# Projecting k and v on 64 gathered frequency rows a head instead of all 1025

**Trace summary.** How to read it: one execution, slowest core, us unless ns; L and a number is a source line. 1 busy time by engine, 2 the same in 40 slices (tenths; PEclk the granted TensorE clock), 3 DMA queues, 4 the chain that set the end, 5 groups by cost and what they waited for, 6 DMA issues and landing times.

```text
span 2991.9 us, 35747 instructions; the slowest of 8 cores (2988.5 to 2991.9 us)
## 1 busy us (share of the span) xinstructions
PE 2847.4 (95%) x14288; PEld 1380.3 (46%) x14288; DVE 1038.8 (35%) x1408; ACT 523.5 (17%) x588; POOL 120.8 (4%) x299
## 2 busy tenths in 40 slices
PE   1499999999999999999999999999999999999999
PEld 1255444444456444444445544444445644444444
DVE  4455462211246455211134546321124633112112
ACT  3232230011022232001003223101102221100110
POOL 3100020000000021000000002000000000000000
PEclk9999999999999999999999999999999999999999
DMA  9998866431432274442342245343244213233212
GB/s 179 158 142 124 191 185 191 116 95 57 134 110 85 57 225 147 117 113 75 82 136 87 78 144 191 106 123 96 70 114 130 85 42 126 73 101 106 78 43 102
DMA packets 154866, 345.11 MB, mean 115 GB/s; under 512 B 60432, under 2 KB 60560, under 8 KB 152848
## 3 DMA queue, kind: packets, MB, share of 16 engines
q1 hardware_dynamic: 132512, 261.02, 31.2%
q0 software_dynamic: 1456, 27.27, 7.5%
q10 hardware_dynamic: 20736, 54.54, 4.6%
HBM read 302.95 MB, written 81.79 MB: 129 GB/s over the span
## 4 chain that ended last, share of the span: by engine, by line
PE 93%; DVE 2%; DMA 2%; issue 1%; ACT 1%; another core or an unknown queue 1%; SPq 0%; POOL 0%; DVEq 0%; ACTq 0%; POOLq 0%
PE pw L647 44%; PE pw L662 22%; PE pw L430 7%; PE pw L469 4%; PE pw L530 4%; PE pw L434 4%; DMA rH<-x 1%; PE pw L665 1%; PE pw L619 1%; PE pw L512 1%; PE pw L497 1%; PE pw L445 1%; PE pw L556 0%; PE pw L626 0%
## 5 line engine op out<-in xcount | busy, mean ns | idle before, releaser
L647 PE MATMUL pw<-xnT,rS 128*128 128x512 bf16 x6144 | 1327.4, 379 | 0.0
L647 PEld LDWEIGHTS pw<-xnT,rS 128*128 128x128 bf16 x6144 | 601.2, 98 | 724.9
L662 PE MATMUL pw<-rW,rH 128*128 128x512 bf16 x3072 | 673.5, 379 | 14.0 <-DVE rH L888 14.0
L888 DVE TENSOR_TENSOR rH<-pw,rH 128x1024 bf16<-128x1024 f32 x192 | 235.0, 1224 | 890.8 <-PE pw L647 889.4
L662 PEld LDWEIGHTS pw<-rW,rH 128*128 128x128 bf16 x3072 | 300.0, 98 | 378.3 <-issue 17.7
L1045 ACT ACTIVATE rH<-pw 128x1024 bf16<-128x1024 f32 x192 | 196.6, 1024 | 1326.3 <-PE pw L647 1326.2
L430 PE MATMUL pw<-rH,rW 128*128 128x342 bf16 x1536 | 340.0, 308 | 0.0
L904 DVE SCALAR_TENSOR_TENSOR rN<-pw,rN 128x1024 f32<-128x1024 f32 x64 | 78.4, 1224 | 549.5 <-PE pw L665 549.5
L434 PE MATMUL pw<-rH,rW 128*128 128x341 bf16 x768 | 236.9, 308 | 0.0
L430 PEld LDWEIGHTS pw<-rH,rW 128*128 128x128 bf16 x1536 | 145.5, 98 | 78.9 <-issue 2.3
L469 PE MATMUL pw<-rW,rH 128*128 128x512 bf16 x512 | 115.8, 379 | 1.3 <-DVE rH L827 1.3
(11 more groups left out here) (165 smaller groups left out, 1534.4 us busy)
## 6 DMA issues: line engine op xcount, KB each, us to landing
rS<-gu_s SPq DMA_DIRECT2D x192, 512.0 KB, 4.1
rN<-x SPq DMA_DIRECT2D x112, 512.0 KB, 4.9
out<-rN ACTq DMA_DIRECT2D x64, 512.0 KB, 2.6
rW<-wd_s SPq DMA_DIRECT2D x12, 2048.0 KB, 12.0
gu_s<-gu POOLq DMA_DIRECT2D x24, 512.0 KB, 11.4
xn_s<-rN ACTq DMA_DIRECT2D x48, 256.0 KB, 2.4
rH<-x SPq DMA_DIRECT2D x16, 512.0 KB, 9.6
rW<-Wq_s SPq DMA_DIRECT2D x4, 2048.0 KB, 15.0
```

What stands on the lines that cost most here:

```text
L647: m = t.matmul(pw[u.slot][:, HALF[eta]], gw[buf][:, g, dc, :], xnT[:, dc, at:at + 512], start=(dc == 0), stop=(dc == 7))
L662: t.matmul(pw[u.slot][:, HALF[eta]], hT[:, hc, i * 128:(i + 1) * 128], wd[:, hc, HALF[eta]], start=(hc == 0), stop=False)
L888: v.tensor_mul(hT[:, hc, :], pw[u.slot][:, :], hT[:, hc, :]) \
```

**Old kernel.**

| what | value |
|---|---|
| median time | 2993.43 us |
| time of the profiled execution | 2993.48 us |
| span in its profile (slowest of 8 cores) | 2991.9 us |
| TensorE matmul busy | 2847.4 us (95%), 14288 matmuls |
| VectorE busy | 1038.8 us (35%) |
| ScalarE busy | 523.5 us (17%) |
| GpSimd busy | 120.8 us (4%) |
| DMA | 345.11 MB, mean 115 GB/s |
| chain that ended last | PE 93%, DVE 2%, DMA 2% |

**Task.**

```python
q, k, v = proj(xn, Wq, bq), proj(xn, Wk, bk), proj(xn, Wv, bv)
q_freq, k_freq, v_freq = rfft(q), rfft(k), rfft(v)          # over time
q_energy = abs(q_freq).mean(-1)
_, idx = top_k(q_energy, 64)                                # per head
attn_score = (q_top.real * k_top.real).sum(-1) / sqrt(64)   # at idx only
attn = softmax(attn_score)
out_freq = broadcast(q_freq.mean(axis=2))                   # all 1025 frequencies
out_freq[idx] = attn * v_top.real
attn_out = irfft(out_freq) @ Wo + bo
ffn = (silu(xn @ Wg.T) * (xn @ Wu.T)) @ Wd.T                # int weights / 127
out = x + attn_out + ffn
```

**Patch.**

- Wq, Wk and Wv come as one tensor of 8 column chunks. q is projected at all frequencies as before; between its chunks the real spectrum is transposed on TensorE and stored to HBM as rows of 1152 (1024 channels, then one-hot marks for the biases).
- The rounds of the top 64 also take max_index. The indices go through an fp32 transpose, and GpSimd issues 8 indirect DMAs of 128 rows (two heads each) from the stored spectrum, and 8 more from a table of cosines.
- k, v and a second q are projected on the 8 x 128 gathered rows; scores and softmax run on 64 values a head; the output is Wo on the weighted rows (y), then 8 x 8 x 2 matmuls with the gathered cosines (oc).
- Gate and up steps 0 to 10 of j = 0 stand between these stages. LayerNorm and folding of the next element move to j = 1.
- At the start VectorE no longer waits for constants ahead of the first LayerNorm. GpSimd's queue casts the weights of q, k, v only after all tiles of x are in, then the 24 gate and up chunks (Wo after the eighth), then issues the first element's gathers, then casts Wd. In the first element the cast goes straight to SBUF, and a copy is stored.

```diff
 # TensorE
-            for c in range(8):
-                project(b, c, "Wk", "ka", "kb", 1)
...
-            for c in range(8):
-                project(b, c, "Wv", "va", "vb", 2)
...
-                over_heads(qk, ("sa", b), ("sb", b))
...
+                project_q(b, c)
+                spectrum_rows(b, c)
+            energies(b)
...
+            for hc in range(6):
+                gate_up(b, 0, hc)
+            t.wait_ge(idx_heads, b + 1)
...
+            for hc in range(6, 9):
+                gate_up(b, 0, hc)
+            t.wait_ge(xsel_ld, 16 * 8 * (b + 1))
+            chosen_turned(b, 0)
+            for i in range(8):
+                if i < 7:
+                    chosen_turned(b, i + 1)
+                chosen_qkv(b, i)
+            read_out("kv", b, 7)
+            u = begin("st", b)
+            t.transpose(pw[u.slot][0:8, 0:128], s_p[:], identf[:]).then_inc(full[u.slot], 1)
+            gate_up(b, 0, 9)
             t.wait_ge(attn_done, b + 1)
+            u = begin("at", b)
+            t.transpose(pw[u.slot][:, 0:8], s_h, identf[0:8, 0:8]).then_inc(full[u.slot], 1)
+            gate_up(b, 0, 10)
...
+            for i in range(8):
+                u = begin("y", b, i)
+                for eta in range(2):
+                    m = t.matmul(pw[u.slot][:, HALF[eta]], at_t[:, i, :], wo[:, i, HALF[eta]],
...
+            for r in range(8):
+                h, f = r // 4, r % 4
+                at = f * 256 + h * 128
+                u = begin("oc", b, r)
+                for i in range(8):
+                    for eta in range(2):
+                        m = t.matmul(pw[u.slot][:, HALF[eta]], tsel[i][:, at:at + 128],
+                                     ysel[i][:, HALF[eta]], start=(i == 0), stop=(i == 7))
+                m.then_inc(full[u.slot], 1)
+            for hc in range(11, 24):
+                gate_up(b, 0, hc)
 # its new functions
+        def spectrum_rows(b, kc):
+            u = begin("xt", b, kc)
+            for dc in range(8):
+                m = t.transpose(pwb[u.slot][:, dc * 128:(dc + 1) * 128],
+                                xr[:, dc, kc * 128:(kc + 1) * 128], identb[:])
+            m.then_inc(full[u.slot], 1)
+        def chosen_turned(b, i):
+            u = begin("xs", b, i)
+            for a in range(9):
+                m = t.transpose(pwb[u.slot][:, a * 128:(a + 1) * 128],
+                                xsel[i][:, a * 128:(a + 1) * 128], identb[:])
+            m.then_inc(full[u.slot], 1)
+        def chosen_qkv(b, i):
+            read_out("xs", b, i)
+            u = begin("kv", b, i)
+            for dc in range(8):
+                t.matmul(pw[u.slot][:, 0:384], xselT[:, i, dc, :], wqkv[:, i, dc, :],
+                         start=(dc == 0), stop=False)
...
 # VectorE
-        v.wait_ge(zeroed, 2)
-        v.wait_ge(const_ld, 16 * 6)
...
+            for it in range(8):
+                then(v.max(out=max8[:], in_=e_t))
+                then(v.max_index(out=idx_u[:, it * 8:(it + 1) * 8], in_max=max8[:], in_values=e_t))
+                then(v.match_replace(out=e_t, in_to_replace=max8[:], in_values=e_t,
+                                     imm_value=-1.0))
+                if it % 2:
+                    gate_times_up(0, it // 2)
 # GpSimd
+        def chosen_rows(b):
+            g.wait_ge(idx_done, b + 1)
...
+            for i in range(8):
+                g.indirect_dma_start(out=xsel[i], out_offset=None, in_=xf_s,
+                                     in_offset=bass.IndirectOffsetOnAxis(ap=idx_p[:, i:i + 1],
+                                                                         axis=0)) \
+                    .then_inc(xsel_ld, 16)
...
+            if t == 11:
+                for i in range(8):
+                    g.wait_ge(xs_ld[i], 32)
+            if t >= 12:
+                for i in (2 * t - 24, 2 * t - 23):
+                    g.dma_start(out=wqkv_flat[i], in_=W_in[i]).then_inc(w_cast[i], 16)
+        for hc in range(24):
+            if hc < 2:
+                g.wait_ge(w_cast[6 + hc], 16)
+            else:
+                g.wait_ge(gu_cast[hc % 2], 16 * (hc // 2))
+            g.dma_start(out=gu_s[hc], in_=gu_in[hc]).then_inc(gu_cast[hc % 2], 16)
+            if hc == 7:
+                g.dma_start(out=Wo_s, in_=Wo_in).then_inc(wo_cast, 16)
         for b in range(NB):
...
+            chosen_rows(b)
+            chosen_cosines(b)
```

More of the change, by code:

```diff
@@ L102, in build_consts @@
     for i, blk in enumerate(blocks):
[L103 to L112, removed]
+        inv[:, i * 256:(i + 1) * 256] = blk
+    w = np.where((FREQ == 0) | (FREQ == 1024), 1.0, 2.0) / L
+    tok = np.stack([n, 1024 - n, 512 - n, 512 + n])
+    tok[:, 0] = (0, 512, 256, 768)
+    tab = cos(FREQ, tok.reshape(-1)) * w[:, None]
+    mark = np.zeros((NF, 128))
+    mark[K0, 96:98] = L
     xl = np.zeros((128, L))
+    xl[32, 0] = 1.0
     xl[48] = 1.0 / SC ** 2
[L117 to L123, removed]
+    xl[64, 128] = 1.0
+    sel = np.zeros((128, 2))
+    sel[49, 0] = L
     eones = np.zeros((128, 8, 16))
@@ L199, in plan_psum @@
[L199 to L212, removed]
+            p.fill("xt", b, c)
+        p.fill("ea", b)
@@ new lines, in plan_psum @@
+        p.fill("eb", b)
+        for hc in range(0, 6):
+            p.fill("g", b, 0, hc)
+            p.fill("u", b, 0, hc)
+        p.fill("ix", b)
+        p.fill("um", b)
+        for hc in range(6, 9):
+            p.fill("g", b, 0, hc)
+            p.fill("u", b, 0, hc)
+        p.fill("xs", b, 0)
+        for i in range(8):
+            if i < 7:
+                p.fill("xs", b, i + 1)
+            p.fill("kv", b, i, reads=2)
+        p.fill("st", b)
+        for hc in range(9, 10):
+            p.fill("g", b, 0, hc)
+            p.fill("u", b, 0, hc)
@@ new lines, in plan_psum @@
+        p.fill("at", b)
+        for hc in range(10, 11):
+            p.fill("g", b, 0, hc)
+            p.fill("u", b, 0, hc)
+        p.fill("wq", b)
+        p.fill("cm", b)
+        p.fill("vt", b)
+        for i in range(8):
+            p.fill("y", b, i)
+        p.fill("co", b)
+        for r in range(8):
+            p.fill("oc", b, r)
+        for hc in range(11, 24):
+            p.fill("g", b, 0, hc)
+            p.fill("u", b, 0, hc)
+        for i in range(8):
+            p.fill("o", b, 0, i)
@@ L294, in build_program @@
     bias_ld = E(nc.semaphore("bias_ld"))
-    cast = {nm: E(nc.semaphore(nm + "_cast")) for nm in ("Wq", "Wk", "Wv", "Wo", "wd")}
+    w_cast = [E(nc.semaphore(f"w{i}_cast")) for i in range(8)]
+    wo_cast = E(nc.semaphore("wo_cast"))
+    wd_cast = E(nc.semaphore("wd_cast"))
     gu_cast = [E(nc.semaphore(f"gu{i}_cast")) for i in range(2)]
+    w_st = E(nc.semaphore("w_st"))
     xs_ld = [E(nc.semaphore(f"xs{i}_ld")) for i in range(8)]
@@ L450, in over_heads @@
                              start=(c == 0), stop=(c == 7))
             m.then_inc(full[ub.slot], 1)
-        def spread(b, j):
-            w = THIRD[j].stop - THIRD[j].start
-            for i in range(4):
-                u = begin("x", b, j, i)
-                for k in range(2):
-                    c = 2 * i + k
-                    m = t.matmul(pw[u.slot][:, k * 512:k * 512 + w], xl[:, c * 128:(c + 1) * 128],
-                                 au[:, THIRD[j]], start=True, stop=True)
+        def chosen_turned(b, i):
[4 more added lines that the diff above has]
+            m.then_inc(full[u.slot], 1)
@@ new lines, in chosen_qkv @@
+        def chosen_qkv(b, i):
+            read_out("xs", b, i)
+            u = begin("kv", b, i)
+            for dc in range(8):
+                t.matmul(pw[u.slot][:, 0:384], xselT[:, i, dc, :], wqkv[:, i, dc, :],
+                         start=(dc == 0), stop=False)
+            t.matmul(pw[u.slot][:, 0:256], xselT[:, i, 8, :], xl[:, i * 256:(i + 1) * 256],
+                     start=False, stop=False)
+            t.matmul(pw[u.slot][:, 256:384], xselT[:, i, 8, :], xm[:, i * 128:(i + 1) * 128],
+                     start=False, stop=True).then_inc(full[u.slot], 1)
@@ new lines, in gate_up @@
+        def gate_up(b, j, hc):
+            buf, n = gw_place(b, j, hc)
+            t.wait_ge(gw_ld[buf], 16 * n)
+            for g, nm in enumerate(("g", "u")):
+                u = begin(nm, b, j, hc)
+                for dc in range(8):
+                    for eta in range(2):
+                        at = j * 1024 + eta * 512
+                        m = t.matmul(pw[u.slot][:, HALF[eta]], gw[buf][:, g, dc, :],
+                                     xnT[:, dc, at:at + 512], start=(dc == 0), stop=(dc == 7))
@@ L462, in spread, with down @@
                 m.then_inc(full[u.slot], 1)
-        def z_chunk(b, kc):
-            u = begin("z", b, kc)
-            ks = slice(kc * 128, (kc + 1) * 128)
-            for c in range(8):
+        def down(b, j, i):
+            tile = j * 8 + i
+            u = begin("o", b, j, i)
+            for hc in range(24):
                 for eta in range(2):
```

(244 more changed lines are left out.)

624 lines of the change are left out of this document (244 added, 380 removed).

**Predicted.** TensorE was taken to bound the kernel outside the first 120 us. From 2993 us, 160 came off for four elements and 43 for the start, and 45 was added for waiting on gathers: 2835 us, range 2785 to 2890.

**After the run.** Run time went down by 3.1%.

The kernel after takes 2898.19 us (median of 4 runs, 2888.5 to 2918.18) against 2993.6 us: a ratio of 0.969, 95% interval 0.963 to 0.976. It is 95 us faster, 63 us short of the forecast of 2835 us and just above the range.

What follows compares the result with a forecast made beforehand.

Steps and rivals of the forecast that it cites:

- The later elements: Every batch element: 113 us of TensorE columns removed, 59 added, 14 taken off for new waits; net 40 us saved.
- 14 us for new waits: Per element, an estimate: rows not yet gathered after step 8, engine hand-overs at gathered tiles, softmax after step 9, y.
- The start: First 150 us, TensorE idle about 105: casts held back until x is in bring folded tokens some 43 us earlier.
- The first element: First gathers stand behind 24 chunk casts ending near 255 to 285 us; TensorE wants rows near 225: about 45 us wait.
- the right cost: Weight casts at the start: 53.5% of 420 us, 225 us of all DMA engines, one chunk every 5.7 us at best.
- The way to slower: Each indirect gather costs a cast chunk's 11.4 us: 70 us wait per element, about 3060 us; chance of slower 0.03.

**Why the prediction was right in direction and too low.**

**The later elements: right.** The forecast counted 113 us of matmul columns removed and 59 added an element, took off 14 us for new waits, and came to 40 us. An element of the rest takes 43 to 45 us less. On core 3 TensorE's busy time fell from 707.1 to 650.3 us (3541 to 3248 matmuls) and its idle time rose from 8.3 to 18.8, so both terms were near: 57 us for 54, and 10 for 14. This is the cause of the gain: k, v, scores, weighting and the inverse transform on 1025 frequencies have left the engine that sets the time.

**The start: right in size, in cause only in part.** 43 us were forecast for casts held back until the input is in, and the first spectrum matmul came 39.6 us earlier. Before, VectorE waited 38 to 40 us for tiles of x on every core; four tiles issued at 35 to 45 us, beside casts of 2 MB from HBM to HBM, took 44 to 63 us to land. After, it waited 7 to 8 us. So tiles held up by casts were the main part, some 32 us, an estimate from these waits. With the casts issued early again, but in eight pieces that go straight to SBUF, VectorE waited 13 to 17 us for x and the first spectrum matmul came only 7.2 us later; so being early doesn't by itself explain the rest, and what in the old casts did, their size or their way through HBM, is open. With VectorE's wait for the constants put back it came 6.0 us later.

**The first element: the step that failed.** The forecast let it gain 40 us like the others and lose 45 us to the gathers of spectrum rows, which stand in GpSimd's queue behind the casts of the 24 chunks of gate and up weights. That is 5 us longer; it became 65.2 us longer, 782.0 us. On core 3 TensorE's idle time in it rose by 117.5 us, where the forecast's 14 and 45 make 59. This term alone is 60 us of the 63 by which the time was missed; the other terms (3 us lost at the start, 12 won on three elements) and the spread of the cores, whose slowest now sets the time, nearly cancel.

The forecast was right that casts would hold the first element, and it used the right cost (53.5% of 420 us before, 54.9% after). It put that cost only on the gathers. In the trace TensorE never got so far: after step 3 of gate and up it waited 69 to 93 us, 91 on the slowest core, for a chunk whose cast had landed at 137 us. The load of that chunk stood in SyncE's queue behind eight stores of cast weights, and those behind 1024 two-byte writes. On the slowest core the last store landed at 300.4 us and the chunk at 302.3. When the gathers came, TensorE waited at most 1.3 us for them. The forecast named neither the stores nor the writes, and priced no load beside casts.

**The cause, shown.** With 20 of the 24 chunk casts left out, and the stores and the writes in SyncE's queue as they were, the first element took 695.5 us instead of 782.0, no wait for a chunk or a gathered row was left, and the kernel took 2818.8 us. The eight stores landed in 16.6 us (median) instead of 67.7. So the DMA work of casting, which the kernel before hid under the projections of k and v, is the limit of the first element now that this cover is gone. Before, the last chunk cast was issued at 263 us and the first gate and up matmul started at 331 us, behind the inverse transform; after, TensorE started on the first chunk at 184 us, while the last chunk cast was issued at 292. Leaving out casts also moves the gathers up in GpSimd's queue, so the gain holds that too, but before it TensorE had hardly waited for them.

**What is a part of it.** The two-byte writes: without them the kernel took 2868.7 us, 29.5 less, nearly all of it in the first element. The eight stores ahead of the chunk loads: with them replaced by second casts of the same weights behind all other casts, TensorE's wait for the chunk went on the slowest core, and four others of 86 us in sum came in its place; the first element took 793.8 us. But 38 of these 86 us came from the second casts themselves, which held up the stores of the output rows; so what the stores cost by their place in the queue is not shown, some 26 us by the estimate that leaves those 38 out. The gathers' place in GpSimd's queue: 24.3 us once the stores were out of the way, where TensorE waited for them.

The Trainium skill, "DMA: Bandwidth & Descriptors", section "Issuing engines are not separate DMA queues", says that DMAs issued by any engine run on the same 16 DMA engines and interleave; this case's traces agree (a 768 KB store from SyncE took 67.7 us at the median beside GpSimd's casts, 16.6 without most of them). The Trainium skill, same page, section "Rules for kernel authors", says that a non-contiguous last dimension becomes one descriptor per element; this case's traces agree (with 128 runs of 16 bytes stored in place of the 1024 of two bytes, 3552 of 67446 packets under 512 B went over four elements).

**The way to slower: did not come.** It let every indirect gather cost 11.4 us, 70 us of wait an element, for about 3060 us (with the forecast's other terms it adds up to 3070). GpSimd issued eight in about 10 us (0.95 us each and 0.27 between), and the second element of core 2 shows no wait for a gathered row.

**What to carry to other kernels.**

When work leaves the busiest engine, look at what ran hidden under it: here 27 MB of weights were cast in the shadow of the projections that the change removed, and the first of four elements gave 65 us back. Price a load by what shares the DMA engines and what stands ahead of it in its queue at that moment, not by its median over the span. Gains at the start are worth having only if the work that they postpone is not wanted next.

**What the runs showed of the hardware that was not expected.**

Issuing can itself be slow: eight stores held SyncE for 44.7 us beside the casts, for 6.1 us without most of them, and everything behind them in that queue waited too.

On the slowest core the granted clock was 0.50 in the idle stretch from 225 to 300 us, 1.2 of 2.4 GHz. There the 64 matmuls after the wait took 16.8 us; at 0.216 us each they take 13.8. So this wait cost some 3 us more than its length. Over the whole first element of core 3 the mean granted clock was 0.93 and 3248 matmuls kept TensorE busy for 661.8 us; in the second it was 0.99, and as many took 650.3.

The later elements differ between cores by up to 15 us (668.2 to 683.0 us for the second), where before all were within 0.1 us. On the slowest core ScalarE stood for 11.05 us ahead of the silu of step 9 in the second element, ended by what the profile calls remote, where another core stood 4.78; what that was is open.
